# Graph layer: neighbour sums in steps of 128 edges instead of 256, and a routed stage whose GpSimd program is written out, with its transposes in another order

## The edit

The neighbour sums use steps of 128 edges: 36 steps for a pair of tiles in place of 19 of 256, so 1152 steps with one gather, one one-hot matrix, one product in a bank of its own and one addition to `y` each; the ring of gathered rows has 12 buffers and that of banks 6. The tables that the edge stage writes change shape accordingly. In the routed stage GpSimd's program is written out for all 136 tiles and takes its indices from the table itself instead of a copy; a scatter waits for the three scatters before it only where the expert changes, and otherwise for none of them beyond what older ones on the same semaphore need. TensorE does the transposes of the next tile's rows before those of the last tile's hidden activations; ScalarE and VectorE follow in that order, the bias comes before the share factor, and the second product waits for its bank to be read rather than for the scaled block.

```diff
 FULL = ROWS // P
 REST = ROWS - FULL * P
 GROUPS = FULL + (REST > 0)
-MACRO = ROWS // 2
 UNIT = 32
 EARLY = 4
 PAIRS = TILES // 2
-STEPS = 19
+STEPS = 36
 ALL_STEPS = STEPS * PAIRS
-assert ALL_STEPS >= MACRO + TILES - 1
-CHUNKS = 2 * STEPS
-COLS = CHUNKS * PAIRS
+assert ALL_STEPS >= ROWS + TILES - 1
 HEADS, HD = 8, 64
 SHARED, ROUTED, FF = 2, 8, 256
 EXPERTS = SHARED + ROUTED
...
 SLOT_TILES = 2 * TILES + ROUTED
 YW = D + ROUTED
 EPS = 1e-5
-GRING = 9
-GATHERS = GRING + 2
+GRING = 12
 ARING = 6
-BANKS = ARING + 1
-assert (STEPS - 1) % ARING == 0 and (CHUNKS - 2) % GRING == 0
+assert STEPS % ARING == 0 and STEPS % GRING == 0
 def wait_apart(eng, passed, sem, value):
...
-                link(nc.vector.tensor_tensor(chunk[:, :], step_f[:, :], wide[:, 1024:1024 + ALL_STEPS], ALU.add))
-                link(nc.vector.tensor_scalar(chunk[:, :], chunk[:, :], 0.0, float(MACRO - 1), ALU.max, ALU.min))
+                link(nc.vector.tensor_tensor(chunk[:, :], step_f[:, :], wide[:, 1536:1536 + ALL_STEPS], ALU.add))
+                link(nc.vector.tensor_scalar(chunk[:, :], chunk[:, :], 0.0, float(ROWS - 1), ALU.max, ALU.min))
-                nc.vector.tensor_scalar(row_of[:, :, 0], chunk[:, :], 2.0, None, ALU.mult)
-                link(nc.vector.tensor_scalar(row_of[:, :, 1], chunk[:, :], 2.0, 1.0, ALU.mult, ALU.add))
-                rows = row_of[:, :, :].rearrange("p s h -> p (s h)")
-                    nc.vector.tensor_scalar(pick[:, g, :], rows, float(g * P), pidx[:, 0:1], ALU.subtract,
+                    nc.vector.tensor_scalar(pick[:, g, :], chunk[:, :], float(g * P), pidx[:, 0:1], ALU.subtract,
-                dstw = T.dst_w[:, :].rearrange("p (t x c) -> p t x c", x=2, c=CHUNKS)
+                dstw = T.dst_w[:, :].rearrange("p (t x c) -> p t x c", x=2, c=STEPS)
-                link(nc.vector.tensor_copy(row_of[:, :, :].rearrange("p s h -> p (s h)"), big[:, 0:COLS]))
-                nc.vector.sem_inc(S["d_tfree"], 1)
-                for h in range(2):
-                    link(nc.vector.tensor_tensor(row_of[:, :, h], row_of[:, :, h], base[:, :], ALU.subtract))
-                nc.vector.tensor_copy(dstw[:, :, 0, :], rows.rearrange("p (t c) -> p t c", c=CHUNKS))
+                nc.vector.tensor_tensor(dstw[:, :, 0, :], big[:, 0:ALL_STEPS].rearrange("p (t c) -> p t c", c=STEPS),
+                                        base[:, :].rearrange("p (t c) -> p t c", c=STEPS), ALU.subtract).then_inc(S["d_tfree"], 1)
-                link(nc.vector.tensor_copy(T.src_t[:, :], big[:, 0:COLS]))
+                link(nc.vector.tensor_copy(T.src_t[:, :], big[:, 0:ALL_STEPS]))
-                nc.vector.tensor_copy(dstw[:, :, 1, :], big[:, 0:COLS].rearrange("p (t c) -> p t c", c=CHUNKS))
+                nc.vector.tensor_copy(dstw[:, :, 1, :], big[:, 0:ALL_STEPS].rearrange("p (t c) -> p t c", c=STEPS))
...
         qT = sb("qT_sb", [P, 2, K, P])
         att = sb("att", [P, D])
         bias = sb("bias", [P, D])
-        idx = sb("idx", [P, 2, CHUNKS], I32)
-        dw = sb("dw", [P, 2, 2 * CHUNKS])
-        rows = sb("rows", [P, GATHERS, D])
-        onehot = sb("onehot", [P, BANKS, 2, P])
-        sums = pb("sums", [P, BANKS, 512])
+        idx = sb("idx", [P, 2, STEPS], I32)
+        dw = sb("dw", [P, 2, 2 * STEPS])
+        rows = sb("rows", [P, GRING, D])
+        onehot = sb("onehot", [P, ARING, P])
+        sums = pb("sums", [P, ARING, 512])
         o_ps = pb("o_ps", [P, 512])
         y = T.y
         qt = A["qT"].rearrange("b p (k a t) -> b a p k t", k=K, a=BLK)
         AHEAD = ARING - 1
-        ATT = (4, 11)
+        ATT = (8, 22)
         PER = STEPS + 2
-        def bank(s):
-            return s % ARING if s < STEPS - 1 else ARING
         def later(s):
...
                 for it in turns(pool, PAIRS // 2):
                     for u in range(2):
                         n = it * 2 + u
-                        nc.gpsimd.tensor_copy(idx[:, u, :], T.src_t[:, bass.ds(n * CHUNKS, CHUNKS)]).then_inc(S["n_idx"], 1)
+                        nc.gpsimd.tensor_copy(idx[:, u, :], T.src_t[:, bass.ds(n * STEPS, STEPS)]).then_inc(S["n_idx"], 1)
                         wait_apart(pool, S["pool_passed"], S["n_idx"], n + 1)
-                        for c in range(CHUNKS):
-                            slot = c % GRING if c < CHUNKS - 2 else GRING + c % 2
-                            if c % 2 == 0 and c < CHUNKS - 2:
-                                back = (c + 1 - GRING) // 2 if c + 1 >= GRING else c // 2 - GRING // 2 - 1
-                                wait_apart(pool, S["pool_passed"], S["agg_done"], n * STEPS + back + 1 + ARING)
+                        for c in range(STEPS):
+                            slot = c % GRING
+                            if c % 2 == 0 and not (isinstance(n, int) and n == 0 and c + 2 <= GRING):
+                                wait_apart(pool, S["pool_passed"], S["agg_done"], n * STEPS + c + 2 - GRING + ARING)
                             pool.indirect_dma_start(out=rows[:, slot, :], out_offset=None, in_=A["h"][:, :],
                                                     in_offset=bass.IndirectOffsetOnAxis(ap=idx[:, u, c:c + 1], axis=0)
                                                     ).then_inc(S["gath"][slot], 16)
...
             @block.vector
             def _(dve):
                 def table(m, slot):
-                    nc.vector.tensor_copy(dw[:, slot, :], T.dst_w[:, bass.ds(m * 2 * CHUNKS, 2 * CHUNKS)]).then_inc(S["n_dw"], 1)
+                    nc.vector.tensor_copy(dw[:, slot, :], T.dst_w[:, bass.ds(m * 2 * STEPS, 2 * STEPS)]).then_inc(S["n_dw"], 1)
                 def build(n, slot, s):
-                    count = n * STEPS + s + (1 if s >= ARING else 0)
-                    if not (isinstance(count, int) and count == 0):
+                    count = n * STEPS + s + 1
+                    if not (isinstance(count, int) and count <= ARING):
                         dve.wait_ge(S["agg_done"], count)
-                    for h in range(2):
-                        c = 2 * s + h
-                        ins = nc.vector.tensor_scalar(onehot[:, bank(s), h, :], T.iota_f[:, :], dw[:, slot, c:c + 1],
-                                                      dw[:, slot, CHUNKS + c:CHUNKS + c + 1], ALU.is_equal, ALU.mult)
-                    ins.then_inc(S["hot"], 1)
+                    nc.vector.tensor_scalar(onehot[:, s % ARING, :], T.iota_f[:, :], dw[:, slot, s:s + 1],
+                                            dw[:, slot, STEPS + s:STEPS + s + 1], ALU.is_equal, ALU.mult).then_inc(S["hot"], 1)
                 table(0, 0)
                 dve.wait_ge(S["n_dw"], 1)
...
                             t = dve.value_load(T.tile_of[0:1, bass.ds(n * STEPS + s, 1)], min_val=0, max_val=TILES - 1)
                             dve.wait_ge(S["agg_done"], n * STEPS + s + 1 + ARING)
                             dve.wait_ge(S["n_y"], n * PER + s + later(s))
-                            nc.vector.tensor_tensor(y[:, t, :], y[:, t, :], sums[:, bank(s), :], ALU.add).then_inc(S["n_y"], 1)
+                            nc.vector.tensor_tensor(y[:, t, :], y[:, t, :], sums[:, s % ARING, :], ALU.add).then_inc(S["n_y"], 1)
                         table((n + 1) % PAIRS, 1 - u)
...
                                 ins.then_inc(S["o_done"], 1)
                             back = s - ARING
-                            if 0 <= back and s < STEPS - 1:
+                            if back >= 0:
                                 pe.wait_ge(S["n_y"], n * PER + back + 1 + later(back))
                             elif not (isinstance(n, int) and n == 0):
-                                pe.wait_ge(S["n_y"], n * PER + (back if s < ARING else 0))
+                                pe.wait_ge(S["n_y"], (n - 1) * PER + STEPS + back + 1 + len(ATT))
                             pe.wait_ge(S["hot"], n * STEPS + s + 1)
-                            for h in range(2):
-                                c = 2 * s + h
-                                slot = c % GRING if c < CHUNKS - 2 else GRING + h
-                                use = (n * ((CHUNKS - 2) // GRING) + c // GRING if c < CHUNKS - 2 else n) + 1
-                                pe.wait_ge(S["gath"][slot], use * 16)
-                                ins = nc.tensor.matmul(sums[:, bank(s), :], onehot[:, bank(s), h, :], rows[:, slot, :],
-                                                       start=(h == 0), stop=(h == 1))
+                            pe.wait_ge(S["gath"][s % GRING], (n * (STEPS // GRING) + s // GRING + 1) * 16)
+                            ins = nc.tensor.matmul(sums[:, s % ARING, :], onehot[:, s % ARING, :], rows[:, s % GRING, :],
+                                                   start=True, stop=True)
                             ins.then_inc(S["agg_done"], 1)
...
                 link(nc.vector.tensor_tensor(inner[:, :], same[:, 0:SLOT_TILES], same[:, 1:SLOT_TILES + 1], ALU.mult))
```

(111 more changed lines are left out.)

## The computation

```python
xn = layernorm(x)
h = xn @ weight.T
gnn = segment_sum(vals[:, None] * h[col], row, num_segments=8192)
x = x + gnn + linear_attention(xn)
t = layernorm(x)
shared = sum(gelu(t @ sw1[n].T + sb1[n]) @ sw2[n].T + sb2[n] for n in range(2))
probs = softmax(t @ gate_w.T + gate_b)
top_v, top_i = top_k(probs, 2)
cw = zeros_like(probs).at[tokens, top_i].add(top_v)
hr = gelu(einsum('td,efd->etf', t, rw1) + rb1[:, None])
oe = einsum('etf,edf->etd', hr, rw2) + rb2[:, None]
out = x + shared + einsum('etd,te->td', oe, cw)
```

## Where the time went without the edit

| | before |
|---|---|
| time, median of 3 runs (lowest to highest) | 4725.27 us (4721.82 to 4730.25) |
| profiled execution: its own time / its span | 4721.92 us / 4720.3 us |
| busy over the span: TensorE, VectorE, GpSimd | 3948.2, 2336.8, 2713.0 us |
| 2000 to 3000 us (neighbour sums): TensorE, VectorE, GpSimd busy; DMA share | 907.49, 515.81, 748.97 us; 0.74 |
| 4100 to 4300 us (routed): TensorE, VectorE, GpSimd busy; DMA share | 168.82, 103.02, 120.43 us; 0.66 |
| first gather of the neighbour sums / end of the last | 1714.65 us / 3322.50 us |
| first and last TensorE work of the routed stage | 4062.89 us / 4700.04 us |

### Profiler output for the unedited kernel

The page is one execution under the profiler, slowest core; times in us unless marked ns, Lnnn a source line. Parts: engine busy times, 40 slices in busy tenths (PEclk is TensorE's granted clock), DMA queues, the critical chain, the costliest instruction groups (busy, mean ns, idle before and its releaser), DMA issues. The chain is left out here.

```text
span 4720.3 us, 53006 instructions
## 1 busy us (share of the span) xinstructions
PE 3948.2 (84%) x12283; PEld 1920.8 (41%) x12284; DVE 2336.8 (50%) x5086; ACT 626.4 (13%) x1106; POOL 2713.0 (57%) x2908
## 2 busy tenths in 40 slices
PE   4878878787878558989899999989799994888886
PEld 2124444444444323333333333333355552666665
DVE  7874434343444215555555555555444447655554
ACT  5001111111111000000000000000011111244443
POOL 0667777777777416777777777777100003355654
PEclk7569989898989779999999999999899997999999
DMA  0011111111111157777777777777211112366665
GB/s 17 5 55 46 37 46 37 46 37 46 37 46 37 33 182 208 215 216 216 212 215 214 216 216 212 216 214 216 95 60 62 56 56 116 64 112 113 114 112 94
DMA packets 261991, 536.53 MB, mean 114 GB/s; under 512 B 75143, under 2 KB 112775, under 8 KB 259566
## 3 DMA queue, kind: packets, MB, share of 16 engines
q0 software_dynamic: 166912, 409.24, 33.6%
q1 hardware_dynamic: 94958, 126.12, 7.8%
HBM read 430.06 MB, written 105.11 MB: 113 GB/s over the span
## 5 line engine op out<-in xcount | busy, mean ns | idle before, releaser
L871 POOL DMA_INDIRECT rows<-h_dram,idx x1216 | 1164.3, 958 | 437.0 <-issue 291.9
L955 PE MATMUL sums<-rows,onehot 128*128 128x512 f32 x2432 | 1215.4, 620 | 189.3 <-DMA rows<-h_dram,idx 134.4
L548 POOL DMA_INDIRECT recs_dram<-ring_r,ring_i x960 | 932.9, 972 | 308.9 <-issue 282.9
L955 PEld LDWEIGHTS sums<-rows,onehot 128*128 128x128 f32 x2432 | 406.3, 189 | 987.9 <-DMA rows<-h_dram,idx 447.8
L906 DVE TENSOR_TENSOR y<-y,sums 128x512 f32 x608 | 417.2, 686 | 683.1 <-PE sums L955 672.7
L888 DVE TENSOR_SCALAR onehot<-iota_f,dw 128x128 f32<-128x128 f32 x1226 | 370.0, 356 | 0.0
L1039 POOL TENSOR_TENSOR rstd<-mv,half 128x4 f32<-128x4 f32 x16 | 16.1, 1009 | 524.5 <-DVE mv L1060 524.5
L1468 POOL DMA_INDIRECT out<-w,idx_r x136 | 216.8, 1594 | 153.6 <-DMA out<-w,idx_r 130.0
L1046 ACT ACTIVATE pr<-logit 128x32 f32<-128x32 f32 x16 | 3.7, 229 | 2058.9 <-DVE logit L1090 2058.9
L1172 PE MATMUL up<-tT,w 128*128 128x512 f32 x512 | 253.1, 658 | 0.0
L1184 PE MATMUL down<-mix,hT 128*128 128x512 f32 x512 | 231.5, 596 | 5.9 <-ACT hT L1051 5.9
(11 more groups left out here) (290 smaller groups left out, 5028.4 us busy)
## 6 DMA issues: line engine op xcount, KB each, us to landing
rows<-h_dram,idx POOLq DMA_INDIRECT x1216, 3.7
xin<-in_x SPq DMA_DIRECT2D x17, 1024.0 KB, 7.2
qT_sb<-qT_dram SPq DMA_DIRECT2D x65, 256.0 KB, 4.2
qT_dram<-qT SPq DMA_DIRECT2D x16, 1024.0 KB, 5.2
h_dram<-h_sb POOLq DMA_DIRECT2D x16, 1024.0 KB, 4.8
y<-in_x SPq DMA_DIRECT2D x8, 2048.0 KB, 22.8
yn_dram<-dst_w SPq DMA_DIRECT2D x64, 256.0 KB, 2.1
out<-y SPq DMA_DIRECT2D x16, 1024.0 KB, 4.3
```

The source lines that it names most:

```text
L548: pool.indirect_dma_start(out=A["recs"][:, :], out_offset=bass.IndirectOffsetOnAxis(ap=ring_i[:, h, c:c + 1], axis=0), in_=ring_r[:, h, c, ...
L871: pool.indirect_dma_start(out=rows[:, slot, :], out_offset=None, in_=A["h"][:, :], in_offset=bass.IndirectOffsetOnAxis(ap=idx[:, u, c:c + ...
L955: ins = nc.tensor.matmul(sums[:, bank(s), :], onehot[:, bank(s), h, :], rows[:, slot, :], start=(h == 0), stop=(h == 1))
```

## Forecast, written ahead of the run

GpSimd was taken to set the pace in both stages, with TensorE the routed limit after the change. Neighbour sums -80, routed stage -106, tables +3 sum to -183 us: predicted 4545 us, 8 in 10 between 4490 and 4620 us.

## On the chip

The edit hardly moved the run time (-0.26%).

The kernel after takes 4710.50 us (median of 9 runs, 4706.83 to 4713.63) where the kernel before takes 4722.06 us in the same comparison: a ratio of 0.9974, 95% interval 0.9964 to 0.9983. That is 12 us, where 180 were forecast. The profiled execution after has a span of 4707.6 us.

The account below looks back on a forecast made before the run.

Parts of the forecast that it names:

- The new order of transposes only hides waits there.: Routed stage: putting the next tile's row transposes first was to hide waits only; no time was charged for it.
- 106 us off the routed stage: Routed stage: 0.78 us less for each of 136 tiles, from 4.68 to 3.9 us a tile, 106 us off.
- 2.1 us a tile of GpSimd's time: Routed stage: index copies, the copy wait and older-scatter waits all go, leaving GpSimd about 2.6 us a tile.
- the 3.9 that TensorE's busy time suggested: Routed stage: TensorE becomes the limit, busy about 3.95 us a tile before, less at full clock, taken as 3.9.
- Dropping 64 gathers of 1.26 us: Neighbour sums: GpSimd's gathers set the pace at 1.26 us each; 64 fewer take 80 us off.
- The tables ahead of the stage: Edge stage: tables have 1152 columns for 1216 but twice the steps, counted as 3 us more.
- The rival by which VectorE could not keep up: Neighbour sums: unhidden addition starts, 1.54 us a step, 260 us more, end about 4880 us; chance of slower 0.04.
- the 0.86 us of the forecast: Neighbour sums: one VectorE addition with one one-hot should take about 0.86 us, under a gather's 1.26 us.

## Review

### Why the forecast of 180 us was wrong, and what each part was worth

**The main cause.** The forecast was 4545 us, 180 below before; the kernel took 4710.5, 12 below. The change is three changes, and one of them takes back what the others give: the new order of the transposes costs 103 us, where the forecast charged it nothing. With the neighbour sums in steps of 128 alone the kernel took 4662.1 us, 63 less than before. With GpSimd's written-out routed program, the earlier bias and the looser wait of the second product added to them, it took 4607.6 us, 54 less again. The whole change, which differs from that kernel only in putting the next tile's rows ahead of the last tile's hidden activations on TensorE, ScalarE and VectorE, took 4710.5 us, 103 more. So the kernel with the old order lies inside the forecast's range of 4490 to 4620 us, near its upper end, and the whole change 90 us above it. On the kernel before, the order alone cost 44 us (4769.5 against 4725.3).

**The step that failed: "The new order of transposes only hides waits there."** The forecast looked at TensorE of the routed stage, where the row transposes do fill a wait: with the new order on TensorE alone, its wait for the hidden activations was 9.0 us between 4140 and 4560 us, and 36.5 with the old order on every engine. The kernel was no faster for it (4611.2 against 4607.6), as TensorE then waited 17.7 us for the low part of those activations, where it had been 1.2. But ScalarE and VectorE work through their queues in program order too: in the kernel after, a cast of hidden activations began 1.31 us after TensorE had finished transposing them, right behind the cast of the next tile's rows. In the new order ScalarE does, for each tile, the scaling of the previous result (0.73 us), the cast of the next rows (0.56), the cast of the hidden activations (0.37); VectorE does the rows' remainder, the low part of the split (0.69), then the hidden remainder (0.41). The second product needs that last remainder, and its own result feeds VectorE's addition (0.69) and then the scaling, which stands first in ScalarE's sequence. So the operations on the next tile's rows, which the second product does not need, stand between two second products, and the ring of product, addition, scaling, rows' cast, rows' remainder, hidden remainder took 4.90 us in a tile followed through; with up to 1.5 us more ahead of every fourth tile, where TensorE's loop turns, the stage ran at 5.04 us a tile. In the old order the rows' two operations stand behind the hidden ones, the way from the addition to the next second product was 0.74 us shorter (2.37 for 3.11), and the stage ran at 4.27. TensorE's wait ahead of the second product was 105 us between 4140 and 4680 us in the kernel after, and 1.2 us between 4140 and 4560 us with the old order. With VectorE alone put back the kernel took 4667.5 us, with ScalarE and VectorE 4611.2 us while TensorE kept the new order: the ring runs over those two queues. VectorE's order is worth 43 us and ScalarE's 56 more once VectorE's is back; ScalarE alone was not put back.

**GpSimd's program: right in direction, too large.** The forecast took 106 us off the routed stage, since the index copies, the wait for them and the wait for older scatters were 2.1 us a tile of GpSimd's time. The program alone gave about 48 us, or 56 with the two small edits (the earlier bias and the looser wait). Two terms were wrong.

GpSimd's sequence shrank by less. The copies and their wait went, but what the rows lay to older scatters was for the most part no such wait: before, GpSimd was idle for the same 0.85 to 0.95 us ahead of 92 of the 112 scatters between 4180 and 4690 us, and in the kernel after, 90 of the 110 between 4140 and 4680 us began 0.8 to 1.0 us after ScalarE's scaled block had ended. Scatters with work waiting came 4.52 us apart before, which bears out that GpSimd set the pace there, and 3.18 us apart with the written-out program and the old order (4329.64 to 4332.82 us): 1.34 us less, not 2.1.

Yet 3.18 us is still below 3.9, so the other term decided. With the written-out program added to the steps of 128 the stage went from 4.65 to 4.33 us a tile, not to the 3.9 that TensorE's busy time suggested. There TensorE still waited 49.8 us between 4140 and 4560 us, about 0.5 us a tile, for the hidden activations from ScalarE, whose input comes from VectorE and that from TensorE's first product. Busy time was taken as the next limit where, by these waits, a chain over three engines was; no run shortened that chain alone.

In the kernel after GpSimd was idle 232 us ahead of its scatters, and it cost nothing: TensorE waited only 9.4 us in all for rows, 9.1 of them ahead of the first tile.

**The neighbour sums: right, somewhat too large.** Dropping 64 gathers of 1.26 us was to give 80 us and gave 72 in the stage; the missing 8 are about what the remaining gathers lost, whose mean rose from 958 to 965 ns over 1152 of them. The tables ahead of the stage cost 6 us, not 3: the two products that spread the step numbers went from 2.4 to 4.1 us each, TensorE's wait for VectorE behind them from 11.4 to 12.5 us; the rest was not followed. The rival by which VectorE could not keep up did not come about: an addition with its one-hot matrix took 1.05 us with work waiting, more than the 0.86 us of the forecast but still less than the 1.26 of a gather.

**What is left open.** The new order costs 105 us in the routed stage with GpSimd's written-out program (576.1 to 681.0) and 43 us with its loop (625.9 to 668.5). Most of that gap is that the loop held the stage at 4.64 us a tile already; but the kernel after is also 12 us slower in the stage than the kernel before with the new order. TensorE's idle time ahead of the row transposes that the profile lays to no wait is 42.8 us in the one and 27.4 us in the other, which is about that much; why it is longer was not tried. Nor were ScalarE's order alone, or each of the two small edits by itself.

### What to carry to other kernels

Before the order of operations of a software pipeline is changed, write down for every in-order engine which operation of the next tile now stands ahead of which operation of this one, and follow the ring from a product through all engines back to the next product: its length, not the busy time of any engine, is the pace when the ring is the longest. An operation for a later tile belongs behind the one that the current product waits for, on every engine of that ring, also when the first engine has time to spare; here it counted on ScalarE and VectorE and hardly on TensorE. And a joined change is judged part by part: here 63 and 54 us of gain stood beside 103 us of loss, and the total of 12 shows none of them.

### What the runs showed of the hardware

The duration in a scatter's row is not that of the transfer. A scatter on GpSimd's row lasts 1.59 us, while the chain of waits of the kernel after has pieces of 4.26 and 4.71 us for its landing:

```profile
4671.00 4.26 DMA out<-w,ids
4676.04 4.71 DMA out<-w,ids
```

The Trainium skill says in "Perfetto Trace Analysis", section "Summary: the profiler window per engine type", that the window of such a DMA ends when the last descriptor has been generated and leaves the data movement out; the trace agrees that the landing is left out, with 1.59 against some 4.5 us. A count of GpSimd's time from such rows sees none of the landing.
